# Attention block: row maxima eleven places ahead of the scores in place of ten

## What was changed

The constant goes from 10 to 11. In the loop everything that counts places by it follows: in each period, the maxima of a step are places 3 + 4p + m of its count where they were 2 + 4p + m (p is the period, m the maximum in it). The first half is complete at p = 3, m = 0 and the second at p = 1, m = 0, where both were at m = 1. The setup computes eleven maxima and the last step five in place of six, with the waits there moved to match.

```diff
-    MAXES_AHEAD = 10
+    MAXES_AHEAD = 11
...
             def finish():
                 first = 2 * LT * (T - 1)
-                for e in range(6):
+                for e in range(5):
...
-                    max_tile(1, 1, 2 + e, tiles[e % 3])
+                    max_tile(1, 1, 3 + e, tiles[e % 3])
...
-                pe.wait_ge(s_maxed, first + 2 * LT - 2)
+                pe.wait_ge(s_maxed, first + 2 * LT - 1)
                 key_totals(LAST - 1, 0, tiles[0])
                 for b in range(LT):
                     for e in range(2):
                         if b == 0:
-                            pe.wait_ge(s_maxed, first + 2 * LT - 1 + e)
+                            pe.wait_ge(s_maxed, first + 2 * LT)
...
             def finish():
                 first = 2 * LT * (T - 1)
-                for e in range(6):
-                    reduce_max(first + MAXES_AHEAD + e, 1, 2 + e, tiles[e % 3])
+                for e in range(5):
+                    reduce_max(first + MAXES_AHEAD + e, 1, 3 + e, tiles[e % 3])
                 max_columns(LAST, 1)
```

## The computation

```python
h = group_norm(x, norm_w, norm_b)                       # 32 groups
qkv = einsum('oc,bcl->bol', qkv_w, h.reshape(B, C, L)) + qkv_b
attn = softmax(einsum('bnqd,bnkd->bnqk', q, k) * 64 ** -0.5)
h = einsum('bnqk,bnkd->bnqd', attn, v)
return einsum('oc,bcl->bol', proj_w, h) + proj_b + x
```

## The kernel as it stood

| what | value |
|---|---|
| time, median of 3 runs | 3583.35 us (3581.27 to 3585.72) |
| profiled execution, own time | 3581.05 us |
| its span | 3579.0 us |
| TensorE (PE) busy | 3434.7 us, 96% |
| PE busy from 200 to 3500 us | 3255.19 of 3300 us, granted clock 1.00 |
| VectorE (DVE) busy | 2774.5 us, 78% |
| GpSimd (POOL) busy | 2716.6 us, 76% |
| ScalarE (ACT) busy | 1975.3 us, 55% |
| chain that ended last | PE 72%, DMA 14%, SyncE's queue (SPq) 5%, DVE 4% |

### Its profile

The page is one execution under the profiler, slowest core; times in us unless marked ns, Lnnn a source line. Parts: engine busy times, 40 slices in busy tenths (PEclk is TensorE's granted clock), DMA queues, the critical chain, the costliest instruction groups (busy, mean ns, idle before and its releaser), DMA issues.

```text
span 3579.0 us, 66353 instructions
## 1 busy us (share of the span) xinstructions
PE 3434.7 (96%) x23864; PEld 1443.1 (40%) x23864; DVE 2774.5 (78%) x2807; ACT 1975.3 (55%) x2409; POOL 2716.6 (76%) x1388
## 2 busy tenths in 40 slices
PE   1899999999999999999999999999999999999999
PEld 1443444444444444444444443443444444444443
DVE  7688778777777777777778777777777788777776
ACT  1355555555555555655555555555556556555554
POOL 1277877877877877877878877878778878877775
PEclk9999999999999999999999999999999999999999
DMA  3011222222222222221221222222222221221122
GB/s 95 19 49 38 62 63 58 59 63 56 57 69 55 63 64 54 63 63 55 55 72 54 61 64 57 55 64 62 55 61 66 55 72 55 55 72 43 49 60 89
DMA packets 214799, 213.03 MB, mean 60 GB/s; under 512 B 122016, under 2 KB 122272, under 8 KB 214432
## 3 DMA queue, kind: packets, MB, share of 16 engines
q1 hardware_dynamic: 214432, 208.37, 21.2%
HBM read 173.15 MB, written 34.61 MB: 58 GB/s over the span
## 4 chain that ended last, share of the span: by engine, by line
PE 72%; DMA 14%; SPq 5%; DVE 4%; issue 3%; ACT 1%; POOL 0%; DVEq 0%; ACTq 0%; POOLq 0%
PE pv L546 22%; PE side L444 8%; PE side L445 7%; PE side L446 7%; PE tile L489 7%; DMA shift<-neg_rows 5%; PE tile L530 5%; PE tile L534 4%; PE tile L532 4%; DMA inverse_sums<-z_inv 3%; DMA neg_rows<-neg_both 3%; SPq L358 2%; DMA z_cols<-z_rows 2%; SPq L347 2%; DVE prob_all L1000 2%
## 5 line engine op out<-in xcount | busy, mean ns | idle before, releaser
L1125 POOL TENSOR_TENSOR key_sums_all<-key_sums_all,prob_all 128x1024 f32<-128x1024 f32 x765 | 1806.9, 2362 | 475.6 <-ACT prob_all L749 443.7
L749 ACT ACTIVATE prob_all<-prob_all,exp_bias 128x1024 f32<-128x1024 f32 x1024 | 1174.8, 1147 | 1131.6 <-DVE prob_all L1000 1123.9
L984 DVE TENSOR_REDUCE neg_max<-tile 128x2 f32<-128x1024 f32 x1024 | 1247.0, 1223 | 553.4 <-PE tile L489 551.3
L1000 DVE TENSOR_TENSOR prob_all<-tile,shift 128x1024 f32<-128x1024 f32 x1024 | 1222.8, 1215 | 106.1 <-DMA shift<-neg_rows 89.7
L546 PE MATMUL pv<-prob_all,v 128*64 128x512 f32 x4096 | 939.0, 600 | 0.3 <-ACT o_raw L775 0.3
L1122 POOL TENSOR_TENSOR key_sums_all<-prob_all 128x1024 f32<-128x1024 f32 x128 | 303.2, 2369 | 246.0 <-ACT prob_all L749 246.0
L546 PEld LDWEIGHTS pv<-prob_all,v 128*64 128x64 f32 x4096 | 271.3, 137 | 534.1 <-issue 508.7
L489 PE MATMUL tile<-k_hi,q_hi 64*128 64x512 f16 x2048 | 412.1, 400 | 37.8 <-issue 13.8
L530 PE MATMUL tile<-q_hi,k_hi 64*128 64x512 f16 x2048 | 390.2, 378 | 20.2 <-DVE prob_all L1000 19.8
L444 PE MATMUL side<-h_hi,w_hi 128*128 128x512 f16 x1016 | 389.7, 384 | 1.4 <-DVE w_lo L933 1.4
L534 PE MATMUL tile<-q_hi,k_lo 64*128 64x512 f16 x2048 | 390.0, 378 | 0.0
(11 more groups left out here) (124 smaller groups left out, 3310.1 us busy)
## 6 DMA issues: line engine op xcount, KB each, us to landing
shift<-neg_rows SPq DMA_DIRECT2D x256, 256.0 KB, 4.2
denom<-inverse_sums SPq DMA_DIRECT2D x256, 128.0 KB, 2.9
x_res<-in_x SPq DMA_DIRECT2D x120, 256.0 KB, 4.6
out_y<-y_tile SPq DMA_DIRECT2D x120, 256.0 KB, 3.5
x_norm<-in_x SPq DMA_DIRECT2D x58, 512.0 KB, 3.7
z_cols<-z_rows SPq DMA_DIRECT2D x256, 2.0 KB, 2.1
prob_all<-in_L_conv_qkv_w SPq DMA_DIRECT2D x3, 1024.0 KB, 13.0
o_hi<-in_x SPq DMA_DIRECT2D x4, 512.0 KB, 5.7
```

What stands on the lines that cost most here:

```text
L749: act.activation(prob[u % SLOTS], prob[u % SLOTS], ACT.Exp, bias=exp_bias[:, 0:1], scale=SCALE).then_inc(s_exp, 1)
L984: dve.tensor_reduce(neg_max[qh][:, :, j, kh], bank[:], AX_X, ALU.max, negate=True).then_inc(s_maxed, 1)
L1000: dve.tensor_tensor(prob[u % SLOTS], bank[:], shift[qh][:], ALU.add).then_inc(s_sub, 1)
L1125: pool.tensor_tensor(acc, acc, prob[u % SLOTS], ALU.add).then_inc(s_pool, 1)
```

## Forecast, written ahead of the run

TensorE was taken to bound the steady state, busy 3255.19 of 3300 us. No gain, 18 us of new idle time over half swallowed, and setup and end cancelling gave plus 7 us: 3590 us, 3579 to 3606 in 8 of 10 cases.

## Measured

About level: a run takes 0.29% less time than it did.

| | before | after |
|---|---|---|
| median, 8 runs each | 3580.84 us (3574.71 to 3585.72) | 3571.45 us (3562.19 to 3574.12) |
| ratio | 1 | 0.9971, 95% interval 0.9959 to 0.9983 |
| profiled execution: own time, span | 3581.05, 3579.0 us | 3570.57, 3568.6 us |
| PE busy, whole span | 3434.7 us | 3430.3 us |
| granted clock, mean of the span | 0.995 | 0.997 |

The change made the kernel 0.29% faster, about 10 us, where I had forecast slightly slower. The profile after, in the view of the earlier trace rows, waits of SyncE's queue: us in total, times, longest.

What follows compares the result with a forecast made beforehand.

Steps and rivals of the forecast that it cites:

- The second half's result is not what its transfer waits for: Period 1: maxima ready at 1759.31 us, transfer issued only at 1761.13 behind the denominators' transfers; VectorE's 1.50 us idle stays.
- The first half has time to spare, so nothing is gained on the end's path: SyncE's 66 waits for reduced maxima, about one a pair, were read as the first half's, with slack: no gain.
- The third maximum of period 1 will stand for K1, the second half of the next step's keys, a mean of 0.3 us, 18 us in all: TensorE at the next pair's place 9: waits while ScalarE writes keys, mean 0.3 us over 62 pairs, 18 us.
- The later wait for the shift swallows over half, which leaves plus 7 us: The later wait for the shift absorbs over half of TensorE's 18 us of new idle time: plus 7 us.
- The way to the other side: Wait for the shift swallows all the new stand, one reduction leaves VectorE's crowded stretch: 3581 us; within 0.2% given 0.42.

## Review

### Why the prediction was wrong: five steps are not like the others

The change moves the row maxima one place further ahead of the scores. It made the kernel 10 us faster (ratio 0.9971, 0.9959 to 0.9983), and 3590 us, slightly slower, had been forecast. The shift below is the transfer that brings the maxima of half the queries from DRAM to all partitions; a stand is idle time of TensorE.

**Main cause, shown.** Before the change, SyncE issues the transfer that brings the first half's maxima to all partitions (two times 256 KB), and a store of 256 KB, between 1.3 us ahead of and 0.8 us behind TensorE's jump back to the loop's start. The packet of TensorE's next instructions then starts only 2.9 to 4.5 us behind the branch, against 1.0 to 1.5 us after the change. In the profiles the taken branch took 5.3 to 7.4 us and left TensorE idle 1.8 to 4.0 us, 13.8 us in five places. One place more of lead sends both 3.1 to 4.8 us ahead of the branch: the branch takes 3.5 to 3.9 us and TensorE idles 1.3 us in all. With the transfer, and so the store behind it, held back at the last step of each round alone, and all else as after the change, the ratio was 1.0007 (0.9998 to 1.0016) and the gain was gone. With a loop body of 16 steps, which has two taken branches and not five, the leads of ten and eleven both had a ratio of 0.9963, and the change showed no gain. By the profiles the five branches gave 15.7 us: 12.5 us of idle time, and the rest because TensorE ran at the lower clock for a while behind two of the five stands. The Trainium skill, "Runtime: NRT & Kernel Launch", section "Instruction fetch mechanics", says that a taken branch whose target is not in the window of fetched instructions forces a DMA fetch ahead of execution; the trace agrees, with 3.5 to 7.4 us for a taken branch, a packet of instructions behind each, and 0.08 us for the branch that falls through.

**"The second half's result is not what its transfer waits for": right.** With that transfer made to wait for one maximum more in every step the kernel took 3571.00 us beside 3570.77 without, and SyncE waited for that maximum once, 4.1 us in the first step.

**"The first half has time to spare, so nothing is gained on the end's path": this step failed.** It asked only when the transfer is needed, by the next step's first addition, and there it had time in 56 of 61 steps, where the interval stayed at 12.745 us. It did not ask what the transfer collides with, took 64 steps as alike, and so put the loop's branches at nothing where they were worth 13 us. The waits of PE in the kernel before had the sign: 13.8 us of "issue" in just five waits of up to 4.0 us, ahead of the line that opens a step. I had divided some 45 us of idle time evenly by 64, 0.7 us each; almost a third of it stood in five places.

**"The third maximum of period 1 will stand for K1, the second half of the next step's keys, a mean of 0.3 us, 18 us in all": right in kind and about in size.** The interval in which it falls grew by 0.26 us, 15.9 us in all, of which 12.9 us are idle time ahead of that maximum in the list of waits.

**"The later wait for the shift swallows over half, which leaves plus 7 us": right in direction; the size stays open, between about 2 and 6 us.** A stand of TensorE ahead of the shift's arrival is paid for the most part out of the wait behind it. With the need for K1 moved back by one maximum, the stand went (13.95 us for this interval, where a kernel with the early need had 14.21 on the same chip), and the next interval was 13.84 us in place of 13.66; the kernel took 0.9963 of the time before, against 0.9971, which the intervals don't tell apart. In the profiles before and after, the two intervals behind the stand gave back 10.4 of its 15.9 us, which leaves 5.5 us. But about 2.5 of the 10.4 us are no swallowed stand: they lie in two steps in which the kernel before ran at a lower granted clock behind a wait for the shift, and the kernel after did not. By the medians, the net cost of all but the branches is the ratio 1.0007 of the kernel with the transfer held at the branch: 2.5 us, between -0.7 and +5.7. So the sum should have read plus 2 to 6 us for the steps and minus 13 to 16 us for the branches.

**The way to the other side** that was named, all of the stand swallowed, 3581 us, is not told apart from this by the medians, and the branch lay outside it.

### What to carry to other kernels

Read a row of waits by its count as well as by its sum: a few long "issue" waits, as many as the loop has taken branches, are no part of the steady state, and a change in when a transfer is issued can remove or make them. Look which transfers are issued within a few microseconds of the busiest engine's jump back, and keep them away from it, or jump less often: a body twice as long alone gave 0.37% here (0.23 to 0.50%), as much as this change. A stand of the bounding engine ahead of a wait that is set by a fixed chain of transfers costs little, so credit and debit across such a wait must be netted before they are multiplied by the number of steps.

### What the runs showed of the hardware

TensorE's taken branch took 3.3 to 3.9 us in the five profiles in which the large transfers had ended at most 0.6 us behind it, and 5.0 to 7.4 us in eleven of the twelve that they crossed; the twelfth took 3.9 us. TensorE's products run on for 3.5 to 3.6 us after its sequencer has begun the branch, and so hide the first 3.4 us or so: 3.71 us left it idle for 0.25 us, 5.85 us for 2.39 us. Behind the branch queue 8 moves a packet of 16 KB, which started 1.0 to 1.6 us after the branch had begun in the first group, 2.6 to 4.5 us in the eleven, and 1.5 us in the twelfth; the branch ended 1.3 to 1.8 us behind the packet's end in all 34. Why the packet starts so late when data are under way, no run here shows.

After two of the five stands TensorE was granted the lower of its two levels, 1.2 GHz, for a part of the stretch behind them. The kernel before, stretches of 6 us behind the third and ahead of and behind the fourth branch's stand, then behind the two waits for the shift at 961.8 and 2204.9 us: busy times by engine, then the granted clock, DMA share and GB/s.

```profile
1684.00:1690.00 6.00, 6.00 (x32) 2.15 (x30) 3.91 (x4) 1.89 (x2) 3.31 (x2) 0.78 0.40 131
2110.00:2116.00 6.00, 2.02 (x11) 0.78 (x9) 1.00 (x1) 2.73 (x3) 3.78 (x3) 1.00 0.40 135
2116.00:2122.00 6.00, 6.00 (x28) 2.03 (x30) 3.49 (x3) 1.15 (x1) 2.71 (x2) 0.72 0.40 134
...
962.00:968.00 6.00, 5.69 (x24) 1.62 (x20) 4.98 (x5) 4.47 (x5) 4.17 (x4) 0.72 0.00 0
2204.50:2210.50 6.00, 5.43 (x22) 1.65 (x24) 5.55 (x6) 4.65 (x5) 2.94 (x2) 0.72 0.00 0
```

The intervals with the third and the fourth branch were 1.7 us longer than the median of 12.80 us plus their idle time (17.02 with 2.54 idle, 18.54 with 3.98), and the other three, with 3.03, 2.39 and 1.82 us idle, within 0.1 us of it. So the idle time's length alone did not decide it.
